# Rewriting the routing stage of a two-layer transformer kernel: statistics moved into the attention ahead, one-hots by scalar compares, a new order of work on every engine

**Profile.** The page is one execution under the profiler, slowest core; times in us unless marked ns, Lnnn a source line. Parts: engine busy times, 40 slices in busy tenths (PEclk is TensorE's granted clock), DMA queues, the critical chain, the costliest instruction groups (busy, mean ns, idle before and its releaser), DMA issues. The chain is left out here.

```text
span 1089.2 us, 21885 instructions
## 1 busy us (share of the span) xinstructions
PE 868.3 (80%) x6472; PEld 580.2 (53%) x6473; DVE 704.8 (65%) x1671; ACT 472.8 (43%) x964; POOL 534.3 (49%) x671
## 2 busy tenths in 40 slices
PE   1598888888888687765999077999999996999970
PEld 0344444444443443255887055777676684769850
DVE  5368877787886556583776454777777854454434
ACT  1046666666667432212665033455555553213320
POOL 0654453545530010207885647777777631077770
PEclk9999999999999795666999577999999998699995
DMA  4700101010000022176999364334445300123337
GB/s 145 253 17 17 41 21 39 20 35 25 20 22 22 10 78 77 39 218 178 330 323 301 98 199 130 92 83 92 87 88 94 61 12 20 58 64 102 99 101 246
DMA packets 93690, 107.78 MB, mean 99 GB/s; under 512 B 22652, under 2 KB 84245, under 8 KB 93269
## 3 DMA queue, kind: packets, MB, share of 16 engines
q1 hardware_dynamic: 67029, 58.93, 17.5%
q0 software_dynamic: 12960, 35.41, 13.4%
q10 hardware_dynamic: 13632, 12.59, 3.4%
HBM read 77.84 MB, written 26.67 MB: 96 GB/s over the span
## 5 line engine op out<-in xcount | busy, mean ns | idle before, releaser
L714 DVE TENSOR_REDUCE a_top<-a_mx 128x2 f32<-128x512 f32 x256 | 170.3, 683 | 46.7 <-PE a_mx L480 45.1
L634 ACT ACTIVATE a_prob<-a_sc 128x512 f32<-128x512 f32 x256 | 151.4, 602 | 101.4 <-PE a_sc L489 100.8
L1936 POOL DMA_INDIRECT b_rows<-d_y,b_ix x128 | 136.4, 1066 | 53.0 <-issue 32.0
L489 PE MATMUL a_sc<-a_qkT 50*128 50x256 bf16 x512 | 95.6, 279 | 15.3 <-DVE a_top L714 13.1
L480 PE MATMUL a_mx<-a_qkT 48*128 48x256 bf16 x512 | 99.1, 287 | 10.8 <-DVE a_qkT L706 8.3
L542 PE MATMUL a_pv<-a_prob,a_va 128*32 128x256 f32 x1024 | 80.3, 398 | 2.5 <-ACT a_prob L634 0.8
L1757 PE MATMUL b_pb<-b_qc,constants 96*128 96x128 f32 x512 | 70.2, 296 | 12.0 <-ACT b_qn L1867 7.2
L356 POOL TENSOR_TENSOR a_ra<-a_qkv,c_cos 128x256 f32<-128x256 f32 x16 | 11.6, 725 | 132.2 <-DVE a_qkv L701 132.2
L1757 PEld LDWEIGHTS b_pb<-b_qc,constants 96*128 96x128 f32 x512 | 64.9, 206 | 16.8 <-ACT b_qn L1867 9.6
L1268 POOL DMA_INDIRECT e_x<-d_xn,e_ids x64 | 67.0, 1046 | 10.8 <-POOL e_ids L1260 10.5
L489 PEld LDWEIGHTS a_sc<-a_qkT 50*128 50x128 bf16 x512 | 30.1, 95 | 70.0 <-DVE a_top L714 25.6
(11 more groups left out here) (318 smaller groups left out, 2083.9 us busy)
## 6 DMA issues: line engine op xcount, KB each, us to landing
e_gu<-in_gu SPq DMA_DIRECT2D x48, 176.0 KB
d_y<-e_y ACTq DMA_DIRECT2D x64, 128.0 KB
e_dn<-in_dn SPq DMA_DIRECT2D x48, 88.0 KB
ahead_gu<-in_gu SPq DMA_DIRECT2D x16, 176.0 KB
ln_x<-in_x SPq DMA_DIRECT2D x4, 512.0 KB, 5.0
a_xn<-x_all SPq DMA_DIRECT2D x16, 128.0 KB
a_cx<-in_ctx SPq DMA_DIRECT2D x16, 128.0 KB, 2.1
constants<-in_wo SPq DMA_DIRECT2D x1, 2048.0 KB
```

What stands on the lines that cost most here:

```text
L489: mm = pe.matmul(sc[h % 2][:, c, :], t[rows, 1, h // 2, c, :], t[rows, 0, h // 2, :, :], start=True, stop=True)
L634: act.activation(prob[h % NPROB][:], sc[h % 2][:], ACT.Exp, scale=float(HD0) ** -0.5).then_inc(exp_done, 1)
L714: dve.tensor_reduce(top[tl.par][:, h // 2, h % 2, :], mx[h % 2][:], AX.X, ALU.max).then_inc(max_done, 1)
L1936: pool.indirect_dma_start(rows[tl.par][:, k, :], None, y_in, bass.IndirectOffsetOnAxis(ap=ix[tl.par][:, k:k + 1], axis=0), bounds_check=NO ...
```

**Old kernel.**

| | us |
|---|---|
| time, median of 3 runs | 1089.27 (1086.0 to 1095.93) |
| time of the profiled execution; its span | 1090.97; 1089.2 |
| busy over the span: PE, DVE, POOL, ACT | 868.3, 704.8, 534.3, 472.8 |
| routing stage on VectorE: first instruction, last starts | 366.20, 493.27 |
| first 16 one-hot steps start; the 16 tiles' one-hots, busy | 440.69; 36.1 (L1139 8.2 + 2.8, L1142 19.5, L1146 5.6) |
| TensorE busy on shared down product, keys and one-hot products | 57.7 (L989 14.7, L1498 8.9, L1006 7.6, L1509 13.3, L1521 3.7, L1532 4.0, L1546 5.5) |
| granted TensorE clock, 400 to 410, 420 to 430, 450 to 460, 480 to 490 | 1.00, 0.50, 0.50, 0.74 |
| share of the DMA engines' time, 510 to 590 | 0.98 to 1.03 in each slice of 10 but one (0.88) |

**Reference program.**

```python
def _route(x, router_weight, e_bias):
    logits = x.astype(jnp.float32) @ router_weight.astype(jnp.float32).T
    scores = jax.nn.sigmoid(logits)
    sc = scores + e_bias
    group_scores = lax.top_k(sc.reshape(n, G, E // G), 2)[0].sum(-1)
    grp_idx = lax.top_k(group_scores, TOPK_GROUP)[1]
    ...
    masked = jnp.where(score_mask > 0, sc, 0.0)
    topk_idx = lax.top_k(masked, K)[1]
    topk_w = jnp.take_along_axis(scores, topk_idx, axis=1)
    topk_w = topk_w / (topk_w.sum(-1, keepdims=True) + 1e-20)
    return (topk_idx, topk_w * SCALE)
...
    oh = jax.nn.one_hot(flat_e, E, dtype=jnp.int32)
    pos = jnp.cumsum(oh, axis=0) - oh
    valid = (pos < CAP).astype(x.dtype)
    buf = jnp.zeros((E, CAP, H), x.dtype).at[flat_e, p].add(x[rows] * valid[:, None])
...
x = x + jnp.tanh(g_ffn[0]) * _L0_ffn_ref(_layernorm(x, axis=-1), ...)   # routed experts + shared MLP
```

**Change tried.**

`bn_stats` and `bn_aggr` of x move into the first attention. In the routing stage two of eight fills of the turned context come ahead of x and the others behind the logits; logits follow the turning by two tiles. The groups are picked by `max` and `match_replace` in place of an 8 x 8 compare. Positions come from more, smaller matmuls and three sums in place of fifteen linked ones. One-hots of a tile are 16 `tensor_scalar` compares with per-partition scalars, with four buffers in place of two. The weights' sum and product are shared out to GpSimd, as are all four rotations of keys. On TensorE the positions come ahead of the shared down product, and the key products are cut up between the tiles' one-hot products. The weights are loaded ahead before the keys are stored. Slots in DRAM are numbered from 1, with row 0 for none.

```diff
@@ -748,8 +749,18 @@
                 dve.tensor_scalar(res[:], pv[1][:, 1, :], bo[:, 0:1], tg[:, 0:1], ALU.add, ALU.mult
                                   ).then_inc(res_done, 1)
 
+            def statistics(tl):
+                dve.wait_ge(x1_done, tl.times(1, 1))
+                dve.bn_stats(x_stats[:, bass.ds(tl.t, 1), :].rearrange("p o k -> p (o k)"),
+                             x1_all[:, bass.ds(tl.t, 1), :].rearrange("p o d -> p (o d)")).then_inc(stats_done, 1)
+
+            def moments(t):
+                dve.wait_ge(stats_done, t + 1)
+                dve.bn_aggr(x_mv[:, t, :], x_stats[:, t, :]).then_inc(mv_done, 1)
+
...
+                    if i == 4 and last2.inside():
+                        statistics(last2)
...
+            statistics(Tile(NT // 2 - 1, 0))
+            for t in range(NT - 1):
+                moments(t)
             gated(Tile(NT // 2 - 1, 1))
...
+            statistics(Tile(NT // 2 - 1, 1))
+            moments(NT - 1)
...
                 sp.wait_ge(sh_out, p + 1)
-                sp.dma_start(shared_out.rearrange("(t p) d -> p t d", p=P)[:, 2 * p:2 * p + 2, :], sh[:]
-                             ).then_inc(sh_stored[0], 16)
-            keys.store(sp)
+                sp.dma_start(shared_out.rearrange("(t p) d -> p t d", p=P)[:, 2 * p:2 * p + 2, :], sh[p % NS][:]
+                             ).then_inc(sh_stored[p % NS], 16)
             sp.wait_ge(idx_done, 1)
             sp.dma_start(idx_out.rearrange("(t p) k -> p t k", p=P), idx[:]).then_inc(stored, 16)
             sp.wait_ge(up_done, 4)
+            sp.wait_ge(down_done, NT // 2)
+            sp.wait_ge(chosen, 1)
             ahead.load(sp, w, ahead_in)
+            keys.store(sp)
+            ahead.loaded(sp, ahead_in)
             sp.wait_ge(stored, 48)
...
+            def fill(of_ctx, f):
+                n, src = fill_no(of_ctx, f), keys.ctx_all if of_ctx else xn_all
+                if not of_ctx:
+                    pe.wait_ge(xn_done, 2 * f + 2)
+                if n >= 2:
+                    pe.wait_ge(turned_out, n - 1)
+                for j in range(4):
+                    t, c = f * 2 + j // KC, j % KC
+                    mm = pe.transpose(turn[n % 2][:, j, :], src[:, t, c * P:(c + 1) * P], ident[:])
+                mm.then_inc(turned, 1)
...
+            def logits_of(f):
+                pe.wait_ge(turned_out, fill_no(False, f) + 1)
+                for t in (2 * f, 2 * f + 1):
+                    for c in range(KC):
+                        mm = pe.matmul(lg[:, t, :], xT[:, c, t * P:(t + 1) * P], rw[:, c, :], start=(c == 0),
+                                       stop=(c == KC - 1))
+                return mm
...
+
+            def shared_down(p):
+                pe.wait_ge(h_done, p // 2 + 1)
...
-            pe.wait_ge(sel_done, 1)
-            for n in range(2):
-                tiles = slice(n * NT // 2, (n + 1) * NT // 2)
-                pe.matmul(lg[:, tiles, :], earlier[:], selb[:, tiles, :], start=True, stop=False)
-                mm = pe.matmul(lg[:, tiles, :], onesb[:], before[:, tiles, :], start=False, stop=True)
-            mm.then_inc(pos_done, 1)
-
+
+            def positions():
+                pe.wait_ge(sel_done, 1)
+                pe.wait_ge(tables_done, 3)
+                for n in range(2):
+                    tl = slice(n * TH, (n + 1) * TH)
+                    pe.matmul(lg[:, tl, :], earlier[:], selb[:, tl, :], start=True, stop=False, skip_group_check=True)
+                    pe.matmul(lg[:, tl, :], minus[:], selb[:, tl, :], start=False, stop=False, skip_group_check=True)
+                pe.wait_ge(pre_done, 1)
+                grouped = lg[:].rearrange("p (g j) e -> p g j e", j=GR)
+                first = selb[:].rearrange("p (g j) e -> p g j e", j=GR)[:, :, 0]
+                for n in range(2):
+                    gq = slice(2 * n, 2 * n + 2)
+                    pe.matmul(grouped[:, gq, 1], onesb[:], first[:, gq], start=False, stop=False,
+                              skip_group_check=True)
+                    pe.matmul(grouped[:, gq, 2:4], onesb[:], pre[:, gq], start=False, stop=False,
+                              skip_group_check=True)
+                for g in range(1, GQ):
+                    tl = slice(g * GR, (g + 1) * GR)
+                    for s in range(g):
+                        mm = pe.matmul(lg[:, tl, :], onesb[:], sums[:, s].unsqueeze(1).to_broadcast([P, GR, E0]),
+                                       start=False, stop=(s == g - 1), skip_group_check=True)
+                mm.then_inc(pos_done, 1)
+
+            def spread(t):
+                pe.wait_ge(hot_done, t + 1)
+                for k in range(K0):
+                    mm = pe.matmul(up[:, 0, 0:E0], onec[t % NH][:, k, :], ev[t % NH][:, k, :],
+                                   start=(t == 0 and k == 0), stop=(t == NT - 1 and k == K0 - 1),
+                                   skip_group_check=True)
+                mm.then_inc(spread_done, 1)
...
+            for f in range(AHEAD_CTX):
+                fill(True, f)
+            for f in range(FILLS):
+                fill(False, f)
+                if f:
+                    logits_of(f - 1)
+            logits_of(FILLS - 1).then_inc(logits_done, 1)
+            for b in range(4):
+                shared_up(b)
+                fill(True, AHEAD_CTX + b)
+            for f in range(AHEAD_CTX + 4, FILLS):
+                fill(True, f)
+            pe.wait_ge(turned_out, 2 * FILLS)
+            positions()
+            pe.wait_ge(shd_done, 1)
+            for p in range(NT // 2):
+                shared_down(p)
+            for t in range(4):
+                keys.latent_keys(pe, t)
+                spread(t)
             pe.wait_ge(sh_out, NT // 2)
-            keys.latent_keys(pe)
-
-            def spread(tl):
-                pe.wait_ge(onec_done, tl.times(1, 1))
-                pe.wait_ge(ev_done, tl.times(1, 1))
-                first, last = tl.t == 0, isinstance(tl.t, int) and tl.t == NT - 1
-                for k in range(K0):
-                    mm = pe.matmul(up[:, 0, 0:E0], onec[tl.par][:, k, :], ev[tl.par][:, k, :],
-                                   start=bool(isinstance(tl.t, int) and first and k == 0),
-                                   stop=(last and k == K0 - 1), skip_group_check=True)
-                mm.then_inc(spread_done, 1)
-
-            pieces = (keys.rotated_keys, keys.key_products, keys.query_products, keys.output_products)
-            for n, piece in enumerate(pieces):
-                spread(Tile(n, 0))
-                spread(Tile(n, 1))
-                piece(pe)
-            with pe.Fori(len(pieces), NT // 2 - 1) as half:
-                spread(Tile(half, 0))
-                spread(Tile(half, 1))
-            spread(Tile(NT // 2 - 1, 0))
-            spread(Tile(NT // 2 - 1, 1))
+            for t in range(4, 8):
+                keys.rotated_keys(pe, t - 4)
+                spread(t)
+            for t in range(8, 10):
+                keys.key_products(pe, t - 8)
+                spread(t)
+            for t in range(10, 12):
+                keys.query_products(pe, t - 10)
+                spread(t)
+            for t in range(12, 16):
+                keys.output_products(pe, t - 12)
+                spread(t)
 
...
+            act.wait_ge(eps_set, 1)
+            act.activation(std[:], x_mv[:, :, 1], ACT.Sqrt, bias=eps[:, 0:1]).then_inc(std_done, 1)
+
+            def turned_fill(of_ctx, f):
+                n, dst = fill_no(of_ctx, f), keys.ctxT if of_ctx else xT
+                act.wait_ge(turned, n + 1)
+                act.copy(dst[:, :, f * 2 * P:(f * 2 + 2) * P].rearrange("p c (t n) -> p t c n", t=2),
+                         turn[n % 2][:].rearrange("p (t c) n -> p t c n", c=KC)).then_inc(turned_out, 1)
+
+            for f in range(AHEAD_CTX):
+                turned_fill(True, f)
+            for f in range(FILLS):
+                turned_fill(False, f)
...
+            act.activation(tg_f[:], gate_f[:], ACT.Tanh).then_inc(tanh_done, 1)
...
+                turned_fill(True, AHEAD_CTX + b)
+            for f in range(AHEAD_CTX + 4, FILLS):
+                turned_fill(True, f)
...
+                if p >= NS:
+                    act.wait_ge(sh_stored[p % NS], 16 * (p // NS))
+                act.copy(sh[p % NS][:], down[p % 2][:]).then_inc(sh_out, 1)
...
+            pool.wait_ge(sel_done, 1)
+            pool.tensor_tensor(wt[:], score[:], selb[:], ALU.mult).then_inc(chosen, 1)
+            keys.rotate(pool, 0)
+            keys.rotate(pool, 1)
+            pool.wait_ge(wsum_done, 1)
+            pool.tensor_scalar(wsum[:], wsum[:], SCALE0, tg_f[:, 0:1], ALU.mult, ALU.mult).then_inc(scaled, 1)
+            pool.wait_ge(scaled, 1)
+            pool.tensor_tensor(wt[:], wt[:], wsum[:].unsqueeze(2).to_broadcast([P, NT, E0]), ALU.mult
+                               ).then_inc(wt_done, 1)
+            keys.rotate(pool, 2)
+            keys.rotate(pool, 3)
```

(243 more changed lines are left out.)

160 lines of the change are left out of this document (40 added, 120 removed).

**Estimate beforehand.** The routing stage was taken as a dependent chain, with TensorE setting the pace behind the positions. Gains of 7.5 + 16 + 14 = 37.5 us, less about 1.5 for statistics, gave 36 and 1053 us, range 1040 to 1073.

**Effect.** Run time went down by 1.4%.

The changed kernel takes 1074.63 us (1073.7 to 1075.92) against 1088.46 us before (1086.0 to 1095.93): ratio 0.9863, 95% interval 0.9835 to 0.9891. That is 13.8 us less, where 36 were forecast, and 1.6 us above the forecast's range of 1040 to 1073. The profiled execution took 1073.7 us, its span is 1071.9 us.

A forecast was written before the change was run, and what follows sets the result against it.

The forecast's parts named there:

- the scores come 7.5 us earlier: Start of the routing stage: statistics' 5.3 us leave, logits close behind the turning; scores at 385 us instead of 392.6.
- A cost of the statistics in the attention: First attention: the statistics moved there add about 1.5 us, taken off the summed gain.
- from the scores to the positions' arrival 23 us: Routing stage: about 19 us of picking on VectorE plus 4 for positions, against 39.2; a gain of 16 us.
- The slots' linked steps: Behind the positions: slots lose about 3 us of linked steps, hidden in the 12 to 16 us gain there.
- 45 us from there, paced by TensorE: From the positions to the stage's last step: TensorE back to back, 45 us against 61.5, 12 to 16 less.
- the price of a narrow compare: VectorE's one-hots: 256 small compares may overlap at about 0.11 us each, 29 us, against 36 for the large ones.
- The forecast's counter-case: VectorE's one-hots: compares without overlap at 350 ns take 90 us, time 1100 us; slower by over 1% had chance 0.03.
- TensorE as the pace: Behind the positions: TensorE, not VectorE, should set the pace, with an estimated 45 us.
- The forecast of a higher clock: TensorE behind the positions: back to back at a clock above the earlier mostly 0.5 to 0.9, 45 us.
- what lies behind only shifts: Experts stage behind routing: held by its transfers, share near 1.0, so it only shifts in time.

**Why the prediction was wrong, and where it held.**

The main cause of the small gain (13.8 us where 36 were forecast): behind the positions VectorE, not TensorE, set the pace, and the change gave it narrow compares that cost more than the wide ones and GpSimd work that stops it. From the first slot step, VectorE's first instruction once the positions are there, to the last instruction of the routing stage the changed kernel took 67.9 us, against 61.5 before and 45 in the forecast. With the wide one-hots put back (three instructions a tile) and the rotations of the keys on GpSimd left out, so that unrotated keys are stored, it took 41.7 us, and the kernel 1049.88 us in place of 1074.63.

**Right in size, in part by luck: the scores come 7.5 us earlier.** They came at 385.65 in place of 392.63 us. About 3 us of it is an earlier start of the stage (363.14 against 366.20), and the starts scatter by as much: the four kernels profiled with the moved statistics start the stage at 363.1 to 366.0 us, the two without at 364.7 and 366.2. A cost of the statistics in the attention, forecast at 1.5 us, can't be told from that scatter. Within the stage the way to the scores shrank by 3.9 us, from 26.4 to 22.5, where 7.5 had been counted. TensorE was busy for 21.8 of the 22.5 us, at a granted clock of 0.57 (0.76 before). In a kernel that differs only behind the scores the clock there was 0.68, and the same way took 19.0 us.

**Right: from the scores to the positions' arrival 23 us.** It took 23.8, against 39.2. The picking without the 8 x 8 compare and the positions placed ahead of the shared down product gave 15.3 us, more than the 13.8 that the kernel gained in all. The slots' linked steps behind the positions lost 3.2 us, as forecast.

**Wrong: 45 us from there, paced by TensorE.** Two steps failed, and both made VectorE's row longer.

First, the price of a narrow compare. It was put at 0.11 us, 29 us for all 256, with no row that shows such a price; the wide form, with 36 us of overlapping durations, takes 2.0 us a tile from start to start, 32 in all. Starts in the changed kernel's trace lie 0.21 us apart behind the expert's compare (64 elements, two per-partition scalars, two operations) and 0.16 behind the slot's (128 elements, one of each): 0.37 a pair, 2.94 a tile, 47 us for 16 tiles. Half as many elements took longer, so elements alone do not set the cost; whether the second scalar or the second operation makes the expert's compare dearer was not tried. The forecast's counter-case, 350 ns each and 90 us for all, comes near the profile's durations (367 and 337 ns in the mean), but these overlap. With only the one-hots put back to three wide instructions a tile, the stretch shrank to 53.0 us and the kernel took 1060.62 us; with only the narrow compares put into the kernel before, it became 12.3 us slower. The Trainium skill, page VectorE: DVE Perf Modes, section "The TRN2 errata — SBUF-src ops pay a fixed extra latency per instruction", says that many small tiles pay a fixed cost each and advises 512 elements or more. The trace agrees in kind. The Trainium skill's formula there, 58 cycles plus elements over the mode's factor at 0.96 GHz, which that section itself finds too low for the duration of a single instruction, gives an estimate of 94 ns for 128 elements at factor 4; the trace has 160 from start to start, and that decides.

Second, a collision that was put at nothing. Before, GpSimd's two rotations ran from 448.4 to 456.9 us, while VectorE waited for the other keys. In the changed kernel all four, and the weights' product, run from 434.8 to 454.0 us, in the midst of the compares. While a GpSimd instruction of a rotation ran, one compare took its whole 1.1 to 1.3 us, and one took 2.0 us beside the weights' product: 12.6 us lost. With the rotations left out the stretch took 56.8 us and the kernel 1064.35. The Trainium skill, page SBUF — State Buffer, section "SBUF: two separate sides", states it as an exclusive lock on a port pair shared by VectorE and GpSimd: whoever starts first keeps it for a whole instruction, against VectorE's instructions in a two-port mode, or with two inputs in SBUF where GpSimd's instruction reads SBUF. The trace agrees as far as it goes: wide compares with two inputs were held, GpSimd was held in turn (2.13 us in place of 1.11), and so were compares with one tensor input, whose mode no trace shows.

The two losses add up: wide one-hots alone saved 15.0 us of the stretch, no rotations alone 11.1, both 26.2. VectorE's row of 67.9 us is 5.7 for the slots, 47 for the compares, 12.6 lost to GpSimd, 1.7 for the weights' sum and under 1 of rest. With 29 for the compares and nothing lost it would have been about 37, an estimate from these terms, and TensorE's 45 the longer.

**Wrong even without the two losses: TensorE as the pace.** With the wide one-hots put back and the rotations left out, VectorE was busy for 41.2 of 42.0 us, and TensorE for 36.9, less than the 45 forecast. The forecast of a higher clock held fully only there: granted 1.00, where in the changed kernel it was 0.70 over the stretch and 0.50 from 434.8 to 453.95 us. TensorE waited for one-hots for 15.9 us, ten times, in the changed kernel, and VectorE never for TensorE between the slots and the last product. With VectorE's row shortened the same products took 36.9 us in place of 51.7, so TensorE's long rows in the changed kernel came with VectorE's pace and did not set it.

**Right: what lies behind only shifts.** From the last instruction of the routing stage to the end it took 595.9 us before and 594.5 after.

**What to carry to other kernels.**

Price a row of small instructions by the distance of their starts, never by elements alone: cutting three wide instructions into sixteen narrow ones made VectorE's tile 2.94 us in place of 2.0. Before work goes to GpSimd, look at what VectorE does at that time: in the kernel before, the rotations lay in VectorE's idle time; in a busy row they took 11.1 of their 13.8 us from the chain. Moving them to another time was not tried. When freed waits make one engine run on, ask again which engine then is the last: here it was VectorE, in the changed kernel and in its three variants.

**What was not expected of the hardware.**

Durations in VectorE's row of compares grew from 0.29 us (at 453.95) to 0.40 (at 476.35) while the starts stayed 0.37 us a pair apart, so mean durations (367 and 337 ns) overstate narrow instructions in such a row. GpSimd held a compare that otherwise takes 0.24 to 0.40 us for 1.1 to 2.0 us. And one sum of 256 elements (`r_pre`) took 3.32 us, beside 0.29 for the like ones behind it, while GpSimd multiplied at the same time (403.56 to 407.44 us); what it costs was not tried apart.
